# The last output projection with tokens on the partitions and gates applied to its result

### What does this kernel compute?

```python
def moe_proj(p):
    y = jnp.einsum('nc,ech->neh', x, p)
    return jnp.einsum('ne,neh->nh', w, y)
q = moe_proj(q_proj).reshape(b, t, -1)
k = moe_proj(k_proj).reshape(b, t, -1)
v = moe_proj(v_proj).reshape(b, t, -1)
scores = jnp.einsum('bth,bsh->bts', q, k) / jnp.sqrt(jnp.asarray(h, q.dtype))
attn = jax.nn.softmax(scores, axis=-1)
o = jnp.einsum('bts,bsh->bth', attn, v).reshape(n, h)
z = jnp.einsum('ne,nh->enh', w, o)
out = jnp.einsum('enh,ehc->nc', z, o_proj)
```

### Which lines change?

The output projection now has a tile of 128 tokens as the stationary operand and four experts' weights (4 x 128 columns) as the moving one: 4 tiles x 4 quarters = 16 units in a group, each of three passes with the high and low parts of the attention's output `o` and of the weights. Units rotate over three PSUM banks. The gate weight is a per-partition scalar on the result: VectorE adds four scaled pieces of a unit to the residual, one after the other, in 10 of the 16 units; in the other 6 ScalarE writes four scaled pieces to SBUF and GpSimd adds them up in `side`, which VectorE adds to the residual at the end of a tile. The gate spreads of the output projection, the multiplications by them and the final transposes are gone. A fourth weight matrix is split into high and low in the routing stage. The first two gate spreads of a group's q, k and v now wait until the banks of the last units have been read.

```diff
+OQ = 4
+BY_ACT = (1, 3, 5, 9, 11, 13)
-    return list(zip(k.p1[0:3], k.p1h, k.p1l)) if n else ...
+    return list(zip(k.p1, k.p1h, k.p1l)) if n else ...
 # GpSimd
+            def sides(g):
+                for i, u in enumerate(BY_ACT):
+                    t, n = u // GT, len(BY_ACT) * g + i
+                    fresh = all(m // GT != t for m in BY_ACT[:i])
+                    pool.wait_ge(ya_r, n + 1)
+                    part = k.scaled[n % 2]
+                    if fresh:
+                        after(pool, put_r, GT * (g - 1) + t + 1)
+                        pool.tensor_tensor(k.side[:, t, :], part[:, 0, :], part[:, 1, :], ALU.add).then_inc(sidechain_r, 1)
+                    for q in range(2 if fresh else 0, OQ):
...
+                        after(pool, sidechain_r, per_group * g + count - 1)
+                        pool.tensor_tensor(k.side[:, t, :], k.side[:, t, :], part[:, q, :], ALU.add).then_inc(sidechain_r, 1)
+                    pool.wait_ge(sidechain_r, per_group * g + count)
+                    pool.sem_inc(side_r, 1)
 # VectorE
+            def mix(g, u):
+                t, q = divmod(u, GT)
+                xt = k.x[:, g * GT + t, :]
+                if u in BY_DVE:
+                    dve.wait_ge(y_r, UNITS * g + u + 1)
+                    for e in range(OQ):
+                        after(dve, chain_r, chained[0])
+                        w = k.ex[:, g * GT + t, OQ * q + e:OQ * q + e + 1]
+                        mm = dve.scalar_tensor_tensor(xt, OUT[u % 3][:, e * D:(e + 1) * D], w, xt, ALU.mult, ALU.add)
+                        mm.then_inc(chain_r, 1)
+                        chained[0] += 1
+                    dve.wait_ge(chain_r, chained[0])
+                    dve.sem_inc(yd_r, 1)
+                if q == GT - 1:
+                    dve.wait_ge(side_r, units_of(BY_ACT, g, u + 1))
+                    dve.tensor_tensor(xt, xt, k.side[:, t, :], ALU.add).then_inc(put_r, 1)
-                    dve.tensor_tensor(k.hs[e % 2][:], k.oT[:], WB[e % 2][:], ALU.mult).then_inc(oz_r, 1)
 # ScalarE
+            def mix(g, u):
+                t, q = divmod(u, GT)
+                n = units_of(BY_ACT, g, u)
+                act.wait_ge(y_r, UNITS * g + u + 1)
+                after(act, side_r, n - 1)
+                for e in range(OQ):
+                    mm = act.activation(k.scaled[n % 2][:, e, :], OUT[u % 3][:, e * D:(e + 1) * D], ACT.Identity,
+                                        scale=k.ex[:, g * GT + t, OQ * q + e:OQ * q + e + 1])
+                mm.then_inc(ya_r, 1)
 # TensorE
+            def unit(g, u):
+                t, q = divmod(u, GT)
+                n = UNITS * g + u
+                if n >= 3:
+                    m, at = divmod(n - 3, UNITS)
+                    if at in BY_DVE:
+                        pe.wait_ge(yd_r, units_of(BY_DVE, m, at) + 1)
+                    else:
+                        pe.wait_ge(ya_r, units_of(BY_ACT, m, at) + 1)
+                four = slice(OQ * q, OQ * q + OQ)
+                three_by(pe, OUT[u % 3][:], (tile(k.oh, t), tile(k.ol, t)), (k.p1h[3][:, four, :], k.p1l[3][:, four, :]))\
+                    .then_inc(y_r, 1)
-                    pe.matmul(O[:], k.p1[3][:, e, :], k.hs[e % 2][:], start=e == 0, stop=e == N - 1).then_inc(oused_r, 1)
+def three_by(pe, out, x, w):
+    (xh, xl), (wh, wl) = x, w
+    pe.matmul(out, xh, wh, start=True, stop=False)
+    pe.matmul(out, xh, wl, start=False, stop=False)
+    return pe.matmul(out, xl, wh, start=False, stop=True)
```

More of the change, by code:

```diff
@@ L235, in ffn_room @@
     if n:
-        k.p1h = [sb(f"proj_high{m}", [128, E1, 128], F32R) for m in range(3)]
-        k.oT, k.pT, k.vt, k.probs = (sb(s, [128, GW]) for s in ("oT", "probsT", "v_rows", "probs"))
+        k.p1h = [sb(f"proj_high{m}", [128, E1, 128], F32R) for m in range(4)]
+        k.p1l.append(sb("proj_low3", [128, E1, 128], F32R))
+        k.oh, k.ol = sb("o_high", [128, GW], F32R), sb("o_low", [128, GW], F32R)
+        k.pT, k.vt, k.probs = (sb(s, [128, GW]) for s in ("probsT", "v_rows", "probs"))
+        k.scaled = [sb(f"scaled{m}", [128, OQ, D]) for m in range(2)]
+        k.side = sb("side", [128, GT, D])
         k.qkv = [sb(f"qkv{m}", [128, GW]) for m in range(3)]
@@ L664, in halves @@
 def halves(k, n):
-    return list(zip(k.p1[0:3], k.p1h, k.p1l)) if n else [(k.ew1, k.ew1h, k.ew1l), (k.ew2, k.ew2h, k.ew2l)]
+    return list(zip(k.p1, k.p1h, k.p1l)) if n else [(k.ew1, k.ew1h, k.ew1l), (k.ew2, k.ew2h, k.ew2l)]
 def route(nc, k, n):
@@ L863, in _ @@
                 mm.then_inc(turned, 1)
-ATTEND_PE, ATTEND_DVE, ATTEND_ACT = (3, 9, 12), (6, 10, 14), (6, 8, 11)
+ATTEND_PE, ATTEND_DVE, ATTEND_ACT = (3, 9, 12), (6, 10, 15), (6, 8, 11, 14)
+LAST_ACT = (3, 6, 10)
 OUT_PE, OUT_AT, ADD_AT = 1, 1, 2
 LAST_PE, LAST_DVE = (2, 9, 13), (5, 9)
+OQ = 4
+BY_ACT = (1, 3, 5, 9, 11, 13)
 def three(pe, out, w, x, first, last):
@@ L1005, in experts1, with units_of @@
     sem = lambda s: k.sem(f"X1_{s}")
[L1006 to L1011, removed]
+    QKV, WB, A, M, OUT = k.bank[0:3], k.bank[3:5], k.bank[5], k.bank[6], (k.bank[3], k.bank[4], k.bank[7])
+    (wb_r, z_r, high_r, low_r, used_r, qkvc_r, qkv_r, s_r, max_r, nms_r, exp_r, sum_r, p_r,
+     pt_r, ptc_r, vn_r, vnc_r, o_r, oh_r, ol_r, y_r, yd_r, chain_r, ya_r, side_r, sidechain_r, put_r, sent_r) = map(sem, (
+        "qkv_wB", "qkv_z", "qkv_high", "qkv_low", "qkv_used", "qkv_copied", "qkv", "scores",
+        "max", "neg_max", "exp", "sum", "probs", "probsT", "probsT_copied", "v_turned", "v_copied", "o", "o_high",
+        "o_low", "out", "out_by_dve", "out_chain", "out_by_act", "side", "side_chain", "out_put", "sent"))
     N, Z = E1, 4
+    UNITS = GT * GT
+    def units_of(mine, g, u):
+        return len(mine) * g + sum(m < u for m in mine)
+    BY_DVE = [u for u in range(UNITS) if u not in BY_ACT]
     with nc.Block() as block:
@@ L1017, in _ @@
             with sp.Fori(0, G) as g:
-                stand(sp, put_r, g + 1)
+                stand(sp, put_r, GT * (g + 1))
                 sp.dma_start(a["out"][:, bass.ds(g * GT, GT), :], k.x[:, bass.ds(g * GT, GT), :]).then_inc(sent_r, 16)
@@ L1023, in _ @@
         def _(pool):
-            with pool.Fori(0, G) as g:
+            def sides(g):
[8 more added lines that the diff above has]
+                    for q in range(2 if fresh else 0, OQ):
+                        count = sum(OQ - all(m // GT != BY_ACT[j] // GT for m in BY_ACT[:j]) for j in range(i)) + q + (not fresh)
+                        per_group = sum(OQ - all(m // GT != BY_ACT[j] // GT for m in BY_ACT[:j]) for j in range(len(BY_ACT)))
+                        after(pool, sidechain_r, per_group * g + count - 1)
+                        pool.tensor_tensor(k.side[:, t, :], k.side[:, t, :], part[:, q, :], ALU.add).then_inc(sidechain_r, 1)
+                    pool.wait_ge(sidechain_r, per_group * g + count)
+                    pool.sem_inc(side_r, 1)
+            for g in range(G):
                 for e in range(N):
@@ L1027, in _ @@
                     pool.tensor_tensor(k.zl[e % Z][:], k.hw[e % 2][:], r2(k.zh[e % Z][:]), ALU.subtract).then_inc(low_r, 1)
+                if g != 0:
+                    sides(g - 1)
+            sides(G - 1)
         @block.vector
         def _(dve):
[L1031 to L1035, removed]
+            chained = [0]
             def attend(g, stage):
@@ L1051, in attend @@
                 if stage == 2:
-                    dve.wait_ge(o_r, g + 1)
-                    dve.tensor_copy(k.oT[:], A[:]).then_inc(oc_r, 1)
+                    dve.wait_ge(oh_r, g + 1)
+                    after(dve, y_r, UNITS * g)
+                    dve.tensor_tensor(k.ol[:], A[:], r2(k.oh[:]), ALU.subtract).then_inc(ol_r, 1)
+            def mix(g, u):
[14 more added lines that the diff above has]
+                    dve.tensor_tensor(xt, xt, k.side[:, t, :], ALU.add).then_inc(put_r, 1)
             def body(g):
@@ L1065, in body @@
                             if e == 0:
-                                dve.wait_ge(oz_r, (G - 1) * N)
                                 attend(g - 1, 2)
-                                add(g - 2)
                             continue
-                        if e == ADD_AT and g != 1:
-                            add(g - 2)
                         if e in ATTEND_DVE:
@@ L1075, in body @@
                     return
[L1076 to L1080, removed]
-                    dve.tensor_tensor(k.hs[e % 2][:], k.oT[:], WB[e % 2][:], ALU.mult).then_inc(oz_r, 1)
-                    if g == G - 1 and e in LAST_DVE:
-                        attend(g, LAST_DVE.index(e))
+                for u in range(UNITS):
+                    mix(g - 1, u)
+                    if g == G - 1 and u in LAST_DVE:
+                        attend(g, LAST_DVE.index(u))
             for g in range(G + 1):
                 body(g)
-            add(G - 1)
         @block.scalar
@@ L1101, in attend @@
                     act.activation(k.pT[:], M[:], ACT.Copy).then_inc(ptc_r, 1)
```

(61 more changed lines are left out.)

### What did one profiled run look like?

One profiled execution on the slowest core, in us unless ns is written; L12 is line 12 of the kernel. 1 busy time (PEld: TensorE's weight loads), 2 busy tenths in 40 slices (PEclk: granted clock), 3 DMA queues, 4 the chain that ended last, 5 costly groups with the idle time before them and its releaser, 6 DMA issues. The chain is left out here.

```text
span 802.2 us, 12672 instructions
## 1 busy us (share of the span) xinstructions
PE 648.3 (81%) x3619; PEld 464.2 (58%) x3634; DVE 407.5 (51%) x916; ACT 340.8 (42%) x669; POOL 370.0 (46%) x555
## 2 busy tenths in 40 slices
PE   1688899845499999478898885518989999999997
PEld 1456666523377777256665653416868658658742
DVE  2455677547544444467767663573223343343364
ACT  1256676643387787145556654202223113113210
POOL 2356565435287787545544440743545135125200
PEclk9899999976599999659979897556999999999999
DMA  2462335400000000022222220000000000000000
GB/s 83 104 194 71 74 75 141 145 16 0 1 0 2 0 0 0 23 53 67 60 61 66 63 73 14 0 0 1 1 1 1 0 14 1 0 14 1 0 14 13
DMA packets 46595, 29.00 MB, mean 36 GB/s; under 512 B 6208, under 2 KB 45136, under 8 KB 45648
## 3 DMA queue, kind: packets, MB, share of 16 engines
q1 hardware_dynamic: 46544, 28.39, 13.2%
HBM read 10.54 MB, written 1.05 MB: 14 GB/s over the span
## 5 line engine op out<-in xcount | busy, mean ns | idle before, releaser
L1027 POOL TENSOR_TENSOR z_low<-hw,z_high 128x512 fp32r<-128x512 f32 x64 | 81.9, 1284 | 139.5 <-ACT z_high L1113 139.5
L902 POOL TENSOR_TENSOR z_low<-hw,z_high 128x512 fp32r<-128x512 f32 x64 | 82.7, 1293 | 34.8 <-ACT z_high L940 32.9
L1113 ACT ACTIVATE z_high<-hw 128x512 fp32r<-128x512 f32 x64 | 40.2, 632 | 134.5 <-DVE hw L1062 134.4
L1062 DVE TENSOR_TENSOR hw<-tT,bank 128x512 f32<-128x512 f32 x64 | 43.6, 686 | 93.0 <-PE bank L1140 83.9
L440 DVE TENSOR_REDUCE negm<-bank 128x4 f32<-128x512 f32 x128 | 82.3, 683 | 16.8 <-PE bank L512 15.9
L385 ACT ACTIVATE pt<-bank 128x512 f32<-128x512 f32 x128 | 69.8, 595 | 35.4 <-PE bank L519 35.2
L875 PE MATMUL bank<-z_high,proj_high 128*128 128x512 f32 x192 | 77.7, 404 | 5.8 <-POOL z_low L1027 5.8
L876 PE MATMUL bank<-z_high,proj_low 128*128 128x512 f32 x192 | 77.4, 403 | 0.0
L877 PE MATMUL bank<-z_low,proj_high 128*128 128x512 f32 x192 | 77.0, 401 | 0.0
L929 DVE TENSOR_TENSOR hw<-hs,bank 128x512 f32<-128x512 f32 x64 | 44.0, 688 | 60.3 <-POOL z_low L902 47.7
L519 PE MATMUL bank<-q2exp,kd 128*128 128x512 f32 x128 | 56.2, 493 | 18.6 <-ACT pt L385 10.4
(11 more groups left out here) (197 smaller groups left out, 1368.0 us busy)
## 6 DMA issues: line engine op xcount, KB each, us to landing
kexp<-kd SPq DMA_DIRECT2D x128, 64.0 KB, 2.1
q2exp<-q SPq DMA_DIRECT2D x128, 64.0 KB, 2.1
proj<-in_proj SPq DMA_DIRECT2D x3, 1024.0 KB, 5.1
ctxc<-in_ctxT SPq DMA_DIRECT2D x32, 64.0 KB, 2.1
ew<-in_ew SPq DMA_DIRECT2D x2, 1024.0 KB
x_res<-in_x SPq DMA_DIRECT2D x1, 1024.0 KB, 4.9
proj_o<-in_proj SPq DMA_DIRECT2D x1, 1024.0 KB, 5.2
out_y<-x_res SPq DMA_DIRECT2D x4, 256.0 KB, 2.5
```

What stands on the lines that cost most here:

```text
L902: eng.tensor_tensor(k.zl[v % Z][:], k.hw[v % 2][:], r2(k.zh[v % Z][:]), ALU.subtract).then_inc(low_r, 1)
L1027: pool.tensor_tensor(k.zl[e % Z][:], k.hw[e % 2][:], r2(k.zh[e % Z][:]), ALU.subtract).then_inc(low_r, 1)
```

### What were the times without the change?

| | before |
|---|---|
| device time, median of 3 | 805.72 us (801.64 to 805.95) |
| span of the profiled execution | 802.2 us |
| TensorE matmul busy | 648.3 us (81%) |
| VectorE busy | 407.5 us (51%) |
| ScalarE busy | 340.8 us (42%) |
| GpSimd busy | 370.0 us (46%) |
| output projection, matmul L1231 | 128 records, 65.1 us busy |
| gate spread, matmul L1140 | 128 records, 60.7 us busy (half are the output projection's) |
| splits of the projection weights, GpSimd L713 | three, 13.6 us |
| TensorE in the stretch 640 to 680 us | 38.2 of 40 us busy, granted clock 1.00 |

### Faster or slower?

Change in run time: +3.8%.

The changed kernel took 837.91 us (median of 4 runs, 832.86 to 840.54) against 805.84 us before (4 runs, 801.64 to 810.25). The ratio is 1.0377, 95% interval 1.0321 to 1.0433: about 30 us slower. The profiled execution's span is 834.6 us, 32.4 more than the span before.

A forecast was written before the change was run, and what follows sets the result against it. The prediction took draining results through VectorE, with its waits, to bound the output projection: 3 to 4 us lost in each of three groups, 11 in all, plus routing's 4, about 15 us slower: 820 us, range 801 to 836.

The forecast's parts named there:

- Routing: Routing stage: a fourth weight split on GpSimd should hold VectorE's chain about 4 us more.
- TensorE's share: Output projection: sixteen units of three passes need only 11.5 us of TensorE, 6 us less per group than 17.6.
- The drain: Output projection: draining a group's results through VectorE, at 1.35 us a unit and with waits, takes about 21 us.
- VectorE stops: Ends of first and third tile: VectorE waits for a sum ScalarE and GpSimd finish some 3 us later; TensorE stops behind.
- The turn to the next group: After a group's output projection: the next group starts cold with spread, product, high and low, about 3 us.
- 1 us a group back: Per group: the transposes and a stall disappear, which takes 1 us off the loss.
- Nothing lost in the last group: Output projection of the last group: no loss, against 3 to 4 us in each of the other three.
- The way to the other side: Output projection: VectorE's 15 us alone bound a group, four gain about 3 us each; about 797 us; chance of faster 0.2.
- A lower clock: TensorE while it waits: a lower clock would add to the loss; no size given.

### Why was the prediction wrong?

The direction and the mechanism were right, the size was not: 820 us (801 to 836) was forecast, 837.9 us was measured. Of the 15 us forecast, 4 were routing's and 11 the output projections': 3 to 4 in each of three groups and nothing in the last. Routing cost its 4. The output projections with their turns lost some 29 us in the profile: 8.5 and 8.4 in the first two groups, 11.8 in the last two together. Two steps failed: the price of draining a group's results on VectorE, which was set too low, and the last group, whose loss was put at nothing.

The main cause of the slower kernel is that the output projection is now paced by VectorE, which applies the gates and adds the results, instead of by TensorE. TensorE can start a group's sixteen units in 11.2 us; VectorE needed 23.1 us to drain them, of which 5.5 were two waits for a sum by ScalarE and GpSimd. With the sums added three units later, which removes those waits and keeps all the work, the kernel took 816.6 us, 1.5% over the kernel before in place of 3.8%. With three of VectorE's four scaled adds per unit also left out, TensorE's passes unchanged, it took 797.4 us, 1% under the kernel before.

Point by point:

- *TensorE's share: 11.5 us a group instead of 17.6.* Right. Once VectorE was out of the way the units started within 11.2 us. The error would have been to stop there: the 6 us gained on the engine that had set the pace are not gained by the kernel.
- *The drain: 21 us a group.* This is the first step that failed; it took 24.1 us from the start of the first unit to the end of VectorE's last add. A unit on VectorE was put at 1.35 us, from a plain 128x128 operation of 0.29 us; the operation used here, which multiplies by a per-partition scalar and adds a second tensor, took 0.35 us, 0.39 us from start to start in a chain in which each needs the one before (four take 1.51 us), and 1.72 us from unit to unit. Ten units make 3.7 us more than was counted, and the drain as a whole came out 3.1 us longer.
- *VectorE stops some 3 us at the end of the first and third tile.* Right: eight waits over the four groups, 22.9 us in all. That they lay on the path is shown by the run that took the sums later and came out 21 us shorter (816.6 against 837.9).
- *The turn to the next group: 3 us from cold.* A little short: 3.5 us from the end of VectorE's last add to the first projection pass. With the drain's 24.1 us and 1.2 us ahead of the first unit, 28.7 us stood against 20.2 before: 8.5 us lost where the prediction's 24 to 25 against 20 made it 4 to 5. Seven passes behind the turn ran at 0.43 us instead of 0.23, but the projections that they belong to took no longer than before (39.9 against 40.5 us). A run meant to price the turn by spreading the gates earlier gave 838.9 us, but it put 2.2 us of a new wait in front of the units, so the turn's part has no run of its own.
- *1 us a group back, from the transposes and a stall that go.* Nearly: the projections of the third and fourth group took 0.6 and 0.7 us less.
- *Nothing lost in the last group.* This step failed, and no reason had been given for it. From the last projections to the end 60.3 us passed instead of 48.4, 11.8 us for the last two groups, against 3 to 4 forecast. The last output projection alone, from its first unit to the end, took 29.1 us (from 805.5) and before 23.7 (from 778.5): 5.4 us lost. It has no next group, but it has the same drain. The attention of the last group stands in line behind the same waits of VectorE in the output projection ahead of it; TensorE waited 3.46 us for that attention's result before it could start the last one.
- *Routing: about 4 us.* Right in the stage: 51.5 us instead of 47.3, and 47.4 with the fourth split moved out. That whole kernel took 837.6 us, too close to 837.9 for its spread to show 4 us. The operation held is a VectorE one with both inputs in SBUF, while GpSimd subtracts two tensors in SBUF; a reduction of VectorE's that ran beside an earlier split kept its 0.42 us. The Trainium skill, page "SBUF — State Buffer", section "Who interferes with whom", says that a VectorE instruction with two SBUF inputs contends with a GpSimd instruction that reads SBUF, and that a reduction does not. The trace agrees: 4.60 us beside the split, 0.42 us without it.
- *The way to the other side: VectorE alone bounds a group, 15 us, and the kernel takes 797 us.* With the waits at the tiles' ends gone VectorE did bound alone, but at 18.0 us a group, and the kernel stayed at 816.6 us. The 15 carried the same price of 1.35 us per unit.
- *A lower clock would add to the loss.* Within the output projections next to nothing. With TensorE kept busy by unused passes in its waits the granted clock in two of them rose from 0.87 and 0.81 to 1.00 and the kernel took 836.0 us. The seven slow passes after each of two turns stayed in that run, so their part, by an estimate from the distances between passes some 3 us, is not shown.

Of the roughly 30 us, the waits at the ends of the tiles account for 18 (by the ratios to the kernel before) to 21 (by the medians). Routing has 4 by the traces. What is left, some 5 to 9, is VectorE's gapless 18 us and the colder turn against the old 20 us a group: with the sums added later, the profile has 23.3 and 23.8 us in the two stretches with a turn (20.2 and 20.4 before) and 51.0 us from the last projections to the end (48.4). How it divides between the drain and the turn stays open. That VectorE's adds weigh in it is shown: with three of four left out the same stretches took 18.6, 18.7 and 39.5 us, less than before the change.

### What carries over to other kernels?

When work moves off the engine that sets the pace, price the engine that receives it by the very operation it will run, in a chain if each needs the one before: here 1.72 us per 128x512 result in four pieces against 0.7 us for the passes that made it. A result scaled per partition in four small pieces costs VectorE far more than one 512-column multiplication of the operand, which took 0.69 us an expert in the old form and ran beside TensorE; a group holds sixteen of either. And an engine that adds in a partial sum from two others should take it as late as the next tile allows; moving that wait took the kernel from 3.8% to 1.5% over the old one.

### What had not been expected of the hardware

VectorE's 128x128 multiply by a per-partition scalar and add, with one input in PSUM, took 350 ns where a plain two-input operation with one input in PSUM took 291 ns. A single VectorE operation of 0.42 us stretched to 4.60 us beside GpSimd's weight split, and the stage around it repeated to 0.01 us in four of the five profiles that have the split there (51.54 or 51.55), while the start of that stage, after code that was the same in all, moved by 5.7 us between profiles. After a wait of about 3 us, TensorE's passes were sometimes at the lower clock (0.43 us apart after the first turn, which has several waits in a row) and sometimes not (0.23 us apart after the 2.81 us wait in the middle of it).
